# Five fixed runs of matmuls into an unread bank while the last pairs are routed

### What is the reference?

```python
B, S, L, D = 16, 100, 361, 256        # images, tokens, context rows, width; all float32
x = x + jnp.tanh(g_xattn[0]) * _L0_xattn_ref(_layernorm(x), ctx_1024, ctx_1024, mask, ...)   # 16 heads of 16
x = x + jnp.tanh(g_ffn[0])   * _L0_ffn_ref(_layernorm(x), ...)      # 8 experts, 256 -> 1024 -> 256, top 2, capacity
x = x + jnp.tanh(g_xattn[1]) * _L1_xattn_ref(_layernorm(x), ctx_1024, ctx_1024, mask, ...)   # 16 heads of 64
x = x + jnp.tanh(g_ffn[1])   * _L1_ffn_ref(_layernorm(x), ...)      # 8 experts, 256 -> 512 -> 256, top 2
return x
```

### What was edited?

A helper multiplies the identity (128x128, float32) by a 128x512 slice of weights, n times, into one PSUM bank. It is called five times: 7 matmuls behind the last W of layer 0's attention, 11 behind its last C, 9 at the start of the later block ahead of the first wait for f_xe (behind a wait for the weights of layer 1's attention), 13 behind the last W of layer 1's attention and 14 behind its last C. None of them signals anything, and nothing reads the bank before it is written anew.

```diff
+def keep_busy(nc, T, bank, w, n):
+
+    for m in range(n):
+        ins = nc.tensor.matmul(bank[:, :], T["ident"][:, :], w, start=True, stop=True)
+    return ins
...
     last_experts = experts_second(nc, T, D_, out, counted)
+    wide_weights = T["wo1"][:, 0:2, :].rearrange("p k d -> p (k d)")
...
                             project(u, unit, sched, i)
+                            if sched is final and unit == ("W", 1, 0, 0):
+                                keep_busy(nc, T, ps_s[0], wide_weights, 13)
+                            if sched is final and unit == ("C", 0, 0, 0):
+                                keep_busy(nc, T, ps_s[0], wide_weights, 14)
...
+    wide_weights = T["wo0"][:, :, :].rearrange("p k d -> p (k d)")
...
                     for u, unit in units[:1]:
                         project(u, unit, sched, i)
+                        if sched is final and unit == ("W", 1, 0, 0):
+                            keep_busy(nc, T, ps_s[1], wide_weights, 7)
+                        if sched is final and unit == ("C", 0, 0, 0):
+                            keep_busy(nc, T, ps_s[1], wide_weights, 11)
...
+        pe.wait_ge(T["weights_in"][1], T["weights_in_value"][1])
+        keep_busy(nc, T, ps[7], T["wo1"][:, 0:2, :].rearrange("p k d -> p (k d)"), 9)
         turn(1, 0, xt_ready.before(0))
         experts(pe, step)
```

### What does the profiler show before the change?

The page is one execution under the profiler, slowest core; times in us unless marked ns, Lnnn a source line. Parts: engine busy times, 40 slices in busy tenths (PEclk is TensorE's granted clock), DMA queues, the critical chain, the costliest instruction groups (busy, mean ns, idle before and its releaser), DMA issues. The chain is left out here.

```text
span 1489.2 us, 35357 instructions
## 1 busy us (share of the span) xinstructions
PE 1299.5 (87%) x10336; PEld 1012.5 (68%) x10336; DVE 865.2 (58%) x2869; ACT 821.1 (55%) x2242; POOL 448.6 (30%) x825
## 2 busy tenths in 40 slices
PE   5898889888449999979999999999999999459991
PEld 3666666666338888868777787878787877336661
DVE  4766566566335645687666767667666767322223
ACT  3887677777335655576555645565555655223332
POOL 6425554454312342530012121121312121322221
PEclk9999999999769999999999999999999999769996
DMA  7943133230043542410000000000000014312215
GB/s 223 365 133 112 54 112 101 68 112 12 12 136 131 198 141 105 122 37 24 12 13 23 11 12 11 14 20 12 23 11 23 0 40 171 125 39 62 64 61 146
DMA packets 45829, 115.03 MB, mean 77 GB/s; under 512 B 9048, under 2 KB 29208, under 8 KB 42044
## 3 DMA queue, kind: packets, MB, share of 16 engines
q1 hardware_dynamic: 38080, 97.26, 20.0%
q0 software_dynamic: 7168, 14.99, 3.1%
q10 hardware_dynamic: 480, 1.64, 0.4%
HBM read 70.42 MB, written 47.65 MB: 79 GB/s over the span
## 5 line engine op out<-in xcount | busy, mean ns | idle before, releaser
L844 ACT COPY b_prob_t<-b_ps_t 128x300 f32<-128x300 f32 x256 | 103.8, 406 | 150.7 <-PE b_ps_t L728 149.0
L836 ACT ACTIVATE b_prob<-b_prob,b_low 100x361 f32<-100x361 f32 x256 | 153.4, 600 | 20.0 <-DVE b_low L984 19.5
L1592 ACT ACTIVATE a_prob<-a_prob,a_low 100x361 f32<-100x361 f32 x256 | 153.3, 601 | 0.2 <-DVE a_low L1735 0.2
L660 PE MATMUL b_ps_p<-b_context_part,b_wk_part 128*128 128x362 f32 x768 | 150.1, 338 | 0.4 <-DVE b_keys_lo L915 0.4
L666 PE MATMUL b_ps_p<-b_wv_part,b_context_part 128*128 128x512 f32 (+1 forms) x576 | 149.7, 404 | 0.0
L1600 ACT COPY a_prob_t<-a_ps_t 128x300 f32<-128x300 f32 x256 | 97.5, 407 | 91.9 <-PE a_ps_t L1494 77.5
L984 DVE CUSTOM_DVE_ANT_0 b_prob<-b_ps_s,b_mask_bias 100x361 f32<-100x361 f32 x256 | 124.7, 531 | 38.3 <-PE b_ps_s L716 18.4
L1735 DVE CUSTOM_DVE_ANT_0 a_prob<-a_ps_s,a_mask_bias 100x361 f32<-100x361 f32 x256 | 121.4, 531 | 33.1 <-PE a_ps_s L1484 24.1
L728 PE MATMUL b_ps_t<-ident,b_prob 100*128 100x100 f32 x768 | 118.5, 263 | 12.8 <-ACT b_prob_t L844 9.7
L660 PEld LDWEIGHTS b_ps_p<-b_context_part,b_wk_part 128*128 128x128 f32 x768 | 125.3, 189 | 1.3 <-DVE b_keys_lo L915 0.7
L728 PEld LDWEIGHTS b_ps_t<-ident,b_prob 100*128 100x128 f32 x768 | 78.2, 142 | 59.4 <-issue 40.1
(11 more groups left out here) (307 smaller groups left out, 2641.9 us busy)
## 6 DMA issues: line engine op xcount, KB each, us to landing
rows_in<-zero SPq DMA_DIRECT2D x44, 514.0 KB, 6.1
w<-in_c_fc SPq DMA_DIRECT2D x8, 1024.0 KB, 7.0
w<-in_c_proj SPq DMA_DIRECT2D x8, 1024.0 KB, 5.7
a_context<-in_ctx SPq DMA_DIRECT2D x16, 361.0 KB, 3.6
b_context<-in_ctx SPq DMA_DIRECT2D x16, 361.0 KB
rows_in<-rows_in SPq DMA_DIRECT2D x8, 514.0 KB, 5.4
f_xe<-rows_in SPq DMA_DIRECT2D x8, 514.0 KB
f_xe<-rows_in SPq DMA_DIRECT2D x32, 128.5 KB
```

The costliest lines, as they stand in the source:

```text
L660: ins = nc.tensor.matmul(bank[:, 0:LN2], w_parts["k"][a][:, k, t * P:(t + 1) * P], cx_parts[s][b][:, k, :], start=m == 0, stop=m == DK * l ...
L836: nc.scalar.activation(prob[0:S, k, 0:L], prob[0:S, k, 0:L], ACT.Exp, bias=low[0:S, k:k + 1], scale=-1.0, accum_out=total[0:S, k:k + 1]).t ...
L1592: nc.scalar.activation(prob[0:S, k, 0:L], prob[0:S, k, 0:L], ACT.Exp, bias=low[0:S, k:k + 1], scale=-1.0, accum_out=total[0:S, h:h + 1]).t ...
```

### What were the times without the change?

| what | value |
|---|---|
| time, median of 3 (range) | 1462.42 us (1462.33 to 1463.84) |
| span of the profiled execution, its own time under the profiler | 1489.2 us |
| PE busy over the span | 1299.5 us (87%) |
| mean granted TensorE clock | 0.948 |
| 385 to 390 us (end of layer 0's attention): PE busy, granted clock | 3.73 us, 0.80 |
| 390 to 395 us: PE busy, granted clock | 0.07 us, 0.50 |
| 395 to 405 us (N, G, C of layer 0's last pair): PE busy, granted clock | 1.65 + 1.76 us, 0.50 |
| 405 to 425 us: PE busy, granted clock | 0.00 us, 0.50 |
| 435 to 440 us: PE busy, granted clock | 5.00 us, 0.93 |
| 1280 to 1285 us (last W of layer 1): PE busy, granted clock | 3.67 us, 1.00 |
| 1285 to 1290 us: PE busy, granted clock | 0.00 us, 0.91 |
| 1295 to 1305 us (N, G, C of layer 1's last pair): PE busy, granted clock | 2.37 + 1.01 us, 0.50 |
| 1320 to 1325 us: PE busy, granted clock | 3.52 us, 0.50 |
| 1325 to 1330 us: PE busy, granted clock | 3.66 us, 0.84 |
| first instructions behind the barrier L1276 | 418.17 us (GpSimd) |

### What happened to the run time?

The edit saved 0.53% of the run time.

After the change the kernel takes 1454.72 us (median of 4 runs, 1453.97 to 1457.28) against 1463.13 us before (4 runs, 1462.33 to 1464.2): ratio 0.9947, 95% interval 0.9932 to 0.9962, which is 5.6 to 9.9 us less.

A forecast was written before the change was run, and what follows sets the result against it. A chain through routing, scatter and read-back sets the end, with TensorE waiting and its links at clock 0.50. Gains of 4.2 + 5.2 = 9.4 us, less 2 us for late runs, give 1455.0 us, range 1451.5 to 1459.6.

The forecast's parts named there:

- 4.2 us of gain in layer 0 and 5.2 in layer 1: Both layers' last routing, turns of f_xe and first expert matmuls: savings at the higher clock, together 9.4 us.
- The step on the first experts: After f_xe lands: layer 0's turn saves 0.9 us, its first 48 matmuls 1.8; layer 1's first tiles and turns about 3.7.
- The step on routing: Each layer's last routing, about 3.4 us of TensorE at clock 0.50, gives back up to 1.5 us if the clock stays up.
- The allowance of 2 us for runs that end late: Both layers: 2 us off the gain, since the clock may be low and some added runs end after what they bridge.
- the reason given for the start of the 7: Layer 0, behind the last W: the granted clock is already 0.50 when the 7 begin.
- The strongest way to the other side: Clock 0.50 throughout: 7, 9, 14 overrun, delaying some 6, 7, 13 us, partly repaid; about 1478 us; chance of slower 0.07.

### Why the prediction held in the total, and which of its steps missed

The change adds 7 matmuls behind the last output projection W of layer 0 and 11 behind its last ranking C, 9 at the start of the next block, and 13 and 14 at the same two places of layer 1; N turns the rows for the last routing, and f_xe are the rows that come back for the experts, which TensorE turns before their matmuls. The forecast was 1455.0 us, by way of a higher granted clock in routing and in the first expert matmuls.

The main cause is TensorE's granted clock, as forecast: in the trace after, the added matmuls have it at its upper level (1.00) when the experts of each layer begin, and the experts' first instructions, on which the end waits, run at that level: the first 48 matmuls of layer 0 in 11.17 us instead of 12.83, the first pair of matmuls of layer 1 in 1.98 us instead of 3.78. With the five runs narrowed from 512 columns to 4, the same number of instructions in the same places, the kernel took 0.9992 of its time before (0.9977 to 1.0007), against 0.9947 (0.9932 to 0.9962) with the full runs. With only the three runs behind the routing it took 0.9950 (0.9932 to 0.9969).

1. That the forecast of 1455.0 us came so near the measured 1454.72 us was in part luck, since terms of its sum were off. It counted 4.2 us of gain in layer 0 and 5.2 in layer 1, and took off 2 for delays, which leaves 7.4. The traces show 8.5 us of gains and 2.7 of delays: 1.9 us net in layer 0 and 3.9 in layer 1, 5.8 in all. The timed gain has an interval of 5.6 to 9.9 us. What it may hold beyond the 5.8 us is not resolved: the stretch from the steady tiles of layer 1's experts to the end alone lasts 154.0 to 156.3 us in the eight traces, whatever was added.

2. The step on the first experts had its size right. In layer 1 the time from the first turn of f_xe to the steady tiles (the first pair of matmuls that takes 1.88 us) fell from 16.95 to 12.99 us, by 4.0 where 3.7 were forecast; in layer 0 the turn and the first 48 matmuls gave 0.93 and 1.67 us where 0.9 and 1.8 were forecast. The layers' gains are their own: with layer 1's two runs alone the ratio was 0.9967 (0.9954 to 0.9979), with layer 0's three alone 0.9977 (0.9965 to 0.9988).

3. The step on routing was too large: up to 1.5 us for each layer's last routing, measured 0.92 and 1.00. Turns and logits ran faster (the turns 0.53 us instead of 0.90), but the counts did not (their last matmul 0.61 us before and after in layer 0). The clock had fallen again by then, after a stretch in which TensorE waits between short instructions: in layer 1 it was 0.93 on average from 1265 to 1270 us and 0.50 from 1270 to 1275. Nor did the routing's gain show in the total: without the 7 and the 13 the ratio is 0.9950 against 0.9947, which the intervals do not tell apart. In layer 1 its 1.00 us went into the wait for the 14, which ended 1.10 us behind the rows; without the 13 they ended as the rows landed.

4. The allowance of 2 us for runs that end late was right in kind and near in size (2.7 us). The 9 and the 14 began at a clock of 0.50, took 10.94 and 15.23 us where the forecast had 8.5 and 13.2 at the upper level, and ended 1.22 and 1.10 us behind the landing of the rows that they bridge. But the reason given for the start of the 7 missed: in the profile after, the W ahead of them ran at 1.00 (1.08 us, where the profile before had 2.00), and they took 6.17 us in the gap. Even so N came no sooner, 9.68 us behind the start of W instead of 9.52: TensorE's time in W was off the path, since N waits for GpSimd, which took up its part of the rows at 366.65 us, behind its scatter of the pair before, though VectorE had ended its part at about 363 us. What the 11 give is not shown: the clock stood at 1.00 behind them from 380 to 385 us, and at 0.50 again from 390 to 395 us, as the 9 ran.

5. The strongest way to the other side, a clock of 0.50 through every run, needed the runs not to raise the clock. They did raise it: from 0.50 to 0.96 between 390 and 400 us, and from 0.50 to 0.89 between 1270 and 1280 us. The measured time is 23 us under that case's 1478 us, a sum that had left out the 13, which by its own price of 1.89 us each would overrun their gap of 12.09 us by 12.5 us.

6. What the forecast had nothing on is that a run may end in time and the clock still fall as the 48 matmuls begin. With the 9 cut to 7 and the 14 to 12, both turns started when the rows landed; layer 1 gained 0.95 us, but in layer 0 the clock fell behind the turn, the 48 matmuls took 12.77 us instead of 11.17, and the ratio stayed at 0.9949 (0.9930 to 0.9968). Whether the late end of the 9 had paid for itself is open. With layer 1's runs left out the 9 were whole and ended as the rows landed, and the 48 matmuls took 12.79 us as well. In both of these executions the clock had also risen sooner behind the start of the run (0.95 and 0.74 on average from 2.6 to 4.6 us behind it, against 0.50 in the trace after), and no run separates the two. So the 1.67 us of the first 48 matmuls stand in two of four traced executions with such a run ahead of the turn (11.17 and 11.18 us, against 12.77 and 12.79); in layer 1 all four with a run behind the routing have the fast first pair.

The Trainium skill says (TensorE: Matmul & The Clock Gate, "Loop structure matters more than you think") that matmuls behind a long DMA wait run cold, which is the lower clock. The trace of before agrees: behind a wait of 24.07 us for f_xe the first 48 matmuls took 12.83 us, and the next expert's 48, in the midst of unbroken work, 11.06.

### What carries over to other kernels?

Where the profile shows a wait on the path, a low granted clock behind it and matmuls that set the end, matmuls with nothing to do but fill the wait can buy back the difference between the durations at the two levels; price it from one group of instructions that the trace has at both. Put them right ahead of the stretch that is to be fast: here the runs behind the routing alone gave the whole gain (0.9950), while the two ahead of it alone gave 0.9972. Size them for the lower clock at which they begin, and look at the landing of what they wait for on another engine that waits for the same data, since a busy TensorE hides that it is late.

### What did the runs show of the hardware?

- In the kernel whose added matmuls have 4 columns, the 22 instructions behind C of layer 0 kept PE busy in the records for 4.83 us, and the granted clock stayed at 0.50:

```profile
374.00:378.00 4.00, 4.00 (x20) 4.00 (x20) 0.05 (x1) 0.00 (x0) 2.96 (x14) 0.50 0.00 0
```

- The moment at which the clock rises or falls is not the same from run to run. The first 48 matmuls, begun at the lower level behind waits of about 24 us, took 12.83 us (before), 12.79 us (the 7 and 13 alone) and 13.69 us (the 13 and 14 alone); the last W of layer 1 took 3.67 us in five of the eight traces and 5.23 to 5.42 in three, though nothing ahead of it had changed in layer 1, and N came 15.7 to 15.8 us behind its start in the five and 17.3 to 17.5 in the three. The Trainium skill says in TensorE: Matmul & The Clock Gate, "What's actually happening", that the number of slow matmuls at the start differs between runs of the same kernel. The 12.83 and 13.69 us, of two kernels that are alike in layer 0, agree.

- The profiled execution of before had its clock lower in layer 0's attention than the one after, 0.96 against 0.99 on average up to the last W, and came to that W 28 us later, at 388.07 instead of 359.98. Its span of 1489.2 us lies above every timed run of that kernel (at most 1468.25 us). One profiled execution can misplace more than a change is worth, in a stretch that the change does not touch.
